# Transposing the convolution taps before they are combined, and a new order for the first pair of graph batches

### What is the reference?

```python
c = relu(bn1(conv1(h)))                    # 1x1 convolution, 128 to 128
x_conv = relu(bn2(conv2(c)) + h)           # 17 taps along the 128 nodes, padding 8
s = h @ w_se.T + b_se                      # 3 numbers per node
A = exp(-|s_n - s_m|^2) * adj              # edge weights
x_nmp = A @ relu(h @ w_msg.T + b_msg)      # messages, aggregated over neighbours
r = sigmoid(Wir [x_conv, x_nmp] + Whr h + b)
z = sigmoid(Wiz [x_conv, x_nmp] + Whz h + b)
n = tanh(Win [x_conv, x_nmp] + bin + r * (Whn h + bhn))
block = (1 - z) * n + z * h
```

### What was edited?

The tap weights are loaded on SyncE's queue (behind the messages' weights, ahead of x of pair 1 and the gate weights; adjacency comes last). TensorE transposes the 17 taps once, in five groups, ScalarE copies them to SBUF (`taps_out`), and all differences are formed there, on transposed taps that lie one after another. Their high and low parts are then read from SBUF by product (`SPLITS`, 13 steps), with no transposes in between; only conv1's matrix and the gates' nine are still transposed and split from PSUM. Both halves of pair 0 are normalized on VectorE. `edges` writes straight into `edge_m[k]`, and `masked_edges` multiplies in place. Pair 0's aggregates go to banks B_HN and B_N and wait for the last gate split; the lists of `first_pair()` are new on all engines. In `iteration`, `messages(t)` stands behind `g` and `g0`, and `adj_transposed` behind the results and the first `conv_out`. The weights of conv1 and messages and the vectors now lie in what becomes `edge_m[0]`; x of pairs 2 and 3 loads once the last split is done. In the three lists of `first_pair` below (ScalarE, VectorE, TensorE, in this order) the removed lines are left out.

```diff
+        edge_m = [sb(f"edge_m{k}", [N, GC]) for k in range(2)]
+        c1_nat, msg_nat = (edge_m[0][:, k * D:(k + 1) * D] for k in range(2))
+        vecs = edge_m[0][0:NVEC, 2 * D:3 * D]
...
+        TAP_GROUPS = (slice(1, 14, 4), slice(3, 16, 4), slice(2, 15, 4), slice(0, 13, 4), slice(16, 17))
+        TAP_BANKS = (B_HN, B_N, B_HN, B_N, B_HN)
+        GRU_PARTS = ((HH, B_N), (IH, B_HN), (IH + 3, B_N))
+        SPLITS = {"conv1": (CONV1, bank[B_N][:, 0:D].unsqueeze(1)),
+                  "g": (FIRST_MAT["g"], taps[:, 1:14:4, :]),
+                  "g0": (FIRST_MAT["g0"], g_d[:, 0:4, :]), "g1": (FIRST_MAT["g1"], g_d[:, 4:9, :])}
+        for f, name in enumerate(("a", "b")):
+            SPLITS[name] = (FIRST_MAT[name], f_first[f][:, 1:8:2, :])
+            SPLITS[name + "0"] = (FIRST_MAT[name + "0"], f_first[f][:, 0:9:2, :])
+            SPLITS[name + "1"] = (FIRST_MAT[name + "1"], f_d[f])
+        for i, (mat, at) in enumerate(GRU_PARTS):
+            SPLITS[f"gru{i}"] = (mat, bank[at][:, 0:3 * D].rearrange("p (m d) -> p m d", d=D))
+        SPLIT_ORDER = list(SPLITS)
+        def splits_until(name):
+            return SPLIT_ORDER.index(name) + 1
...
-            return ((B_CA, B_R, B_Z), (B_F1, B_R, B_Z))[t] if t < 2 else (B_HN, B_R, B_Z)
+            return ((B_CB, B_R, B_Z), (B_F1, B_CA, B_CB))[t] if t < 2 else (B_HN, B_R, B_Z)
+        def nmp_bank(t, k):
+            return bank[B_F[k]] if t else bank[(B_HN, B_N)[k]]
...
+            sp.dma_start(c2_nat, conv2_w.rearrange("o i k -> o (i k)")).then_inc(c2_in, 16)
+            load_x(1, 0)
+            load_x(1, 1)
+            sp.dma_start(hh_nat, w_hh.rearrange("(a o) i -> o a i", a=3)).then_inc(gruw_in, 16)
+            sp.dma_start(ih_nat, w_ih.rearrange("(a o) i -> o a i", a=3)).then_inc(gruw_in, 16)
             load_adj(0, 0)
             load_adj(0, 1)
...
+            sp.wait_ge(w_lo_ready, splits_until("gru2"))
+            for s in (2, 3):
                 for k in range(2):
                     load_x(s, k)
...
-            act.dma_start(c2_nat, conv2_w.rearrange("o i k -> o (i k)")).then_inc(c2_in, 16)
...
+            def weights_high(name):
+                mat, src = SPLITS[name]
...
+                act.activation(w_hi[:, mat:mat + src.shape[1], :], src, ACT.Copy).then_inc(w_hi_ready, 1)
+            def taps_out(c):
+                act.wait_ge(tapT_done, c + 1)
+                group = taps[:, TAP_GROUPS[c], :]
+                act.activation(group, bank[TAP_BANKS[c]][:, 0:group.shape[1] * D].rearrange("p (m d) -> p m d", d=D),
+                               ACT.Copy).then_inc(taps_ready, 1)
...
-                act.activation(edge, bank[dist_banks(t)[k]][:, :], ACT.Exp).then_inc(edge_ready, 1)
+                wait(act, nmp_done, 2 * (t - 1) + k + 1)
+                act.activation(edge_m[k][:, :], bank[dist_banks(t)[k]][:, :], ACT.Exp).then_inc(edge_ready, 1)
...
             def first_pair():
+                weights_high("conv1")
                 h_copies(0, 0)
                 h_copies(0, 1)
+                taps_out(0)
+                act.wait_ge(bn_chain, 7)
+                conv1_out(0, 0)
+                weights_high("g")
+                taps_out(1)
+                conv1_out(0, 1)
+                g_copies()
+                taps_out(2)
+                taps_out(3)
+                taps_out(4)
+                a1_high_sums(0)
+                weights_high("g0")
+                a1_high_phases(0)
+                weights_high("g1")
                 tap_copies()
                 last_tap_copy()
+                weights_high("a")
                 message_relu(0)
+                g_scaled(0)
+                weights_high("a0")
+                weights_high("a1")
+                weights_high("b")
                 dist_sides_out(0)
+                weights_high("b0")
                 edges(0, 0)
+                weights_high("b1")
                 edges(0, 1)
+                x_normed(1, 0)
+                weights_high("gru0")
+                weights_high("gru1")
+                x_normed(1, 1)
+                weights_high("gru2")
+                h_copies(1, 0)
+                conv_high(0, 0)
+                conv_high(0, 1)
                 nmp_high(0, 0)
                 nmp_high(0, 1)
                 h_copies(1, 1)
+                message_relu(1)
                 conv1_out(1, 0)
                 conv1_out(1, 1)
                 hh_n_half(0, 0)
                 dist_sides_out(1)
+                a1_high_sums(1)
                 gate_r(0, 0)
                 gate_z(0, 0)
                 edges(1, 0)
+                edges(1, 1)
                 gate_n(0, 0)
+                a1_high_phases(1)
+                hh_n_half(0, 1)
                 x_normed(2, 0)
+                x_normed(2, 1)
                 nmp_high(1, 0)
                 nmp_high(1, 1)
...
                 x_moments(0, GB, slice(0, GB))
                 x_stats(0, 1)
                 x_moments(1, PB, slice(GB, PB))
+                x_normed_first(0)
+                x_normed_first(1)
                 dve.wait_ge(msgT_done, 1)
                 dve.tensor_copy(w_ms[:, 0:D], bank[B_Z][:, D:2 * D]).then_inc(w_ms_ready, 1)
+                weights_low("conv1")
+                h_low(0, 0)
                 vector_columns()
+                h_low(0, 1)
+                norm_columns()
+                weights_low("g")
+                dve.wait_ge(dve_const, DVE_CONSTS)
+                phase_sums(0)
+                first_differences()
+                dve.wait_ge(bias_in, 32)
+                messages(0)
+                a1_low_sums(0)
+                weights_low("g0")
+                a1_low_phases(0)
+                weights_low("g1")
                 odd_differences(0)
+                weights_low("a")
                 second_differences(0)
+                common_part(0)
+                weights_low("a0")
+                weights_low("a1")
+                odd_differences(1)
+                residual(0, 0)
+                parity_part(0, 0)
+                weights_low("b")
+                x_stats(1, 0)
+                x_stats(1, 1)
+                x_moments(2, 2 * PB, slice(0, PB))
                 dist_sides(0)
+                second_differences(1)
+                conv_out(0, 0, 0)
+                conv_out(0, 0, 1)
+                weights_low("b0")
+                residual(0, 1)
                 adj_transposed(0, 0)
+                weights_low("b1")
+                parity_part(0, 1)
                 masked_edges(0, 0)
                 adj_transposed(0, 1)
                 masked_edges(0, 1)
+                weights_low("gru0")
+                weights_low("gru1")
+                weights_low("gru2")
+                conv_out(0, 1, 0)
+                conv_out(0, 1, 1)
+                h_low(1, 0)
+                conv_low(0, 0)
+                conv_low(0, 1)
                 nmp_low(0, 0)
                 nmp_low(0, 1)
                 h_low(1, 1)
                 messages(1)
+                dist_sides(1)
                 phase_sums(1)
                 x_stats(2, 0)
                 x_stats(2, 1)
                 x_moments(3, 3 * PB, slice(0, PB))
                 adj_transposed(1, 0)
                 n_hidden(0, 0)
                 n_argument(0, 0)
                 z_times_h(0, 0)
+                adj_transposed(1, 1)
+                z_times_n(0, 0)
+                gates_out(0, 0)
                 masked_edges(1, 0)
                 masked_edges(1, 1)
+                a1_low_sums(1)
+                a1_low_phases(1)
                 nmp_low(1, 0)
                 nmp_low(1, 1)
...
                 if ahead:
                     phase_sums(t)
                 parity_part(s, 0)
-                if ahead:
-                    adj_transposed(t, 0)
-                    adj_transposed(t, 1)
                 result(s - 1, 0, OUT_BANKS[0])
                 result(s - 1, 1, OUT_BANKS[1])
                 conv_out(s, 0, 0)
                 conv_out(s, 0, 1)
                 if ahead:
+                    adj_transposed(t, 0)
+                    adj_transposed(t, 1)
                     masked_edges(t, 0)
                     masked_edges(t, 1)
                 parity_part(s, 1)
...
-                        pe.wait_ge(edge_ready, 2)
+                        pe.wait_ge(b_added, 1)
+                        pe.wait_ge(convf_ready, 4)
...
+                if t == 0:
+                    pe.wait_ge(w_lo_ready, splits_until("gru2"))
                 for b in range(GB):
-                    m = pe.matmul(by_graph(bank[B_F[k]])[:, b], ms_b[:, k * GB + b, 0:D],
+                    m = pe.matmul(by_graph(nmp_bank(t, k))[:, b], ms_b[:, k * GB + b, 0:D],
...
             def first_pair():
                 pe.wait_ge(const_set, 4)
                 keep_warm(8)
+                conv1_transpose()
                 pe.wait_ge(msgw_in, 16)
                 pe.transpose(bank[B_Z][:, D:2 * D], msg_nat[:, :], ident[:, :]).then_inc(msgT_done, 1)
+                h_transposes(0, 0)
```

(31 more changed lines are left out.)

350 lines of the change are left out of this document (103 added, 247 removed).

### What does the profiler show before the change?

The page is one execution under the profiler, slowest core; times in us unless marked ns, Lnnn a source line. Parts: engine busy times, 40 slices in busy tenths (PEclk is TensorE's granted clock), DMA queues, the critical chain, the costliest instruction groups (busy, mean ns, idle before and its releaser), DMA issues.

```text
span 341.4 us, 5929 instructions
## 1 busy us (share of the span) xinstructions
PE 300.5 (88%) x2053; PEld 273.4 (80%) x2053; DVE 257.9 (76%) x612; ACT 182.6 (53%) x331; POOL 22.1 (6%) x33
## 2 busy tenths in 40 slices
PE   4496958866899999999999999999999999999970
PEld 4385947755789888998899889988998899899870
DVE  5588865497689968996898689877988696856353
ACT  1566417465753685458545864496539752720330
POOL 6200020012000200020002000200010000000000
PEclk9996996999999999999999999999999999999996
DMA  7980900215505730483029301931093002001001
GB/s 227 207 160 9 223 16 2 76 50 131 115 2 120 162 89 4 95 175 100 2 66 196 110 2 35 208 98 31 12 218 82 0 2 60 5 0 35 29 4 59
DMA packets 28321, 27.46 MB, mean 80 GB/s; under 512 B 2532, under 2 KB 19956, under 8 KB 28164
## 3 DMA queue, kind: packets, MB, share of 16 engines
q1 hardware_dynamic: 27392, 25.63, 32.9%
q10 hardware_dynamic: 740, 1.38, 1.2%
q0 software_dynamic: 160, 0.07, 0.4%
HBM read 22.88 MB, written 4.19 MB: 79 GB/s over the span
## 4 chain that ended last, share of the span: by engine, by line
PE 67%; issue 20%; ACT 5%; DMA 2%; DVE 2%; POOL 2%; SPq 1%; DVEq 0%; ACTq 0%; POOLq 0%
PE bank L994 19%; PE bank L995 19%; PE bank L996 19%; PE bank L1096 4%; PE bank L1065 2%; PE bank L1156 2%; DMA msg_nat<-in_L_gnn_w_msg 2%; ACT h_hi L382 2%; ACT h_f L381 1%; POOL rstd L319 1%; PE bank L1088 1%; ACT x_norm L383 1%; PE bank L1043 1%; SPq L251 0%; DVE place L757 0%
## 5 line engine op out<-in xcount | busy, mean ns | idle before, releaser
L994 PE MATMUL bank<-a_hi,w_hi 128*128 128x248 f32 (+2 forms) x328 | 96.3, 294 | 1.7 <-issue 1.0
L995 PE MATMUL bank<-a_lo,w_hi 128*128 128x248 f32 (+2 forms) x328 | 92.3, 281 | 0.0
L996 PE MATMUL bank<-a_hi,w_lo 128*128 128x248 f32 (+2 forms) x328 | 92.3, 281 | 0.0
L994 PEld LDWEIGHTS bank<-a_hi,w_hi 128*128 128x128 f32 x328 | 63.3, 193 | 3.2 <-issue 2.6
L995 PEld LDWEIGHTS bank<-a_lo,w_hi 128*128 128x128 f32 x328 | 63.4, 193 | 0.6
L996 PEld LDWEIGHTS bank<-a_hi,w_lo 128*128 128x128 f32 x328 | 63.1, 193 | 0.0
L994 PE MATMUL bank<-h_hi,w_hi 128*128 128x512 f32 (+1 forms) x66 | 27.0, 409 | 6.6 <-ACT place L450 2.6
L319 POOL TENSOR_TENSOR rstd<-var_eps,halves 128x8 f32<-128x8 f32 (+1 forms) x9 | 14.8, 1642 | 228.7 <-DVE var_eps L605 228.7
L390 ACT ACTIVATE a_f<-bank,bn_shift,bn_scale 128x512 f32<-128x512 f32 x16 | 12.5, 779 | 29.6 <-PE bank L996 29.5
L995 PE MATMUL bank<-h_lo,w_hi 128*128 128x512 f32 (+1 forms) x66 | 25.9, 393 | 0.0
L996 PE MATMUL bank<-h_hi,w_lo 128*128 128x512 f32 (+1 forms) x66 | 25.9, 393 | 0.0
(11 more groups left out here) (141 smaller groups left out, 664.2 us busy)
## 6 DMA issues: line engine op xcount, KB each, us to landing
adj_in<-in_adj SPq DMA_DIRECT2D x64, 256.0 KB, 6.1
place<-in_x SPq DMA_DIRECT2D x32, 64.0 KB, 2.0
out<-x_slot SPq DMA_DIRECT2D x32, 64.0 KB
out<-place SPq DMA_DIRECT2D x32, 64.0 KB
x_slot<-in_x SPq DMA_DIRECT2D x28, 64.0 KB, 2.4
place<-in_L_gnn_conv_w ACTq DMA_DIRECT2D x1, 1088.0 KB, 6.4
place<-in_L_gnn_w_ih SPq DMA_DIRECT2D x1, 384.0 KB, 12.8
x_slot<-in_x ACTq DMA_DIRECT2D x4, 64.0 KB, 2.5
```

What stands on the lines that cost most here:

```text
L994: pe.matmul(out, w_hi[:, mat, :], hi, start=start, stop=False)
L995: pe.matmul(out, w_hi[:, mat, :], lo, start=False, stop=False)
L996: final = pe.matmul(out, w_lo[:, mat, :], hi, start=False, stop=stop)
```

### How fast was the old version?

| | |
|---|---|
| runs (us) | 341.25, 345.27, 345.34; median 345.27 |
| the profiled execution | 343.25 us, span 341.4 us, mean granted TensorE clock 0.972 |
| busy, share of the span | TensorE 88%, its weight loads 80%, VectorE 76%, ScalarE 53%, GpSimd 6% |
| chain that ended last | TensorE 67%, issue 20%, ScalarE 5%, DMA 2%, VectorE 2% |

### Faster or slower?

The edit saved 4.5% of the run time.

The changed kernel takes 329.03 us (median of 4 runs, 327.82 to 329.32) against 344.61 (4 runs, one more than above, 341.25 to 345.34): a ratio of 0.9545, 95% interval 0.9511 to 0.9579. It is **faster**; the forecast was 330. The profiled execution took 329.03 us with a span of 327.2.

A forecast was written before the change was run, and what follows sets the result against it. The first pair's chain of hand-overs bounds what can be gained: 15.4 us from the new lists less 2 for hand-overs gives 13.4, iterations 0; 343.25 - 13.4 - 0 = 329.9, so 330 us, range 324 to 338.

The forecast's parts named there:

- The bound: Only the first pair has time to give, as a chain of hand-overs with no engine full: 13.4 us gained.
- the signs named in advance: Right if h transposes near 9 us, `g` 23, `b0` 43, first gate product 59, iteration 1 76, iterations 35.2.
- Stage 1 and 2: Span start to product `g`: earlier weights, h transposes at 9.1, vectors 10.9, `g` at 23.0 instead of 30.13 us.
- Stage 3: From `g` at 23 to the third gate split at 50.7 us: every engine waits for VectorE's list.
- Stages 4 and 5: Aggregates from 50.7; ScalarE's second h copies to 55.1; first gate product 58.7; iteration 1 at 74.4 us before hand-overs.
- the 2 us taken back for hand-overs: First pair: some 25 hand-overs counted as zero, at 0.05 to 0.1 us each, reduce the gain to 13.4 us.
- the walk's 74.4: Start of iteration 1 by the stage sums, against 89.85 us before: 15.4 us earlier, before hand-overs are taken off.
- The clock: Idle stretches near 36 to 42 us let `b0` and `b1` run slow: 2.5 us, all but about 0.5 hidden.
- the slower rival: TensorE never leaves the lower clock between `g` and iteration 1: 350.5 us, chance 0.06.
- The iterations: Moving `messages` gains 0.6 us, moved adjacency transposes cost 0.65 at the aggregate: net 0, bounds -3.6 to +9 over six.
- Masks in time (326): Rival: in the iterations the mask is done in time, so they also keep 0.6 us: 326, chance 0.13.
- The late first pair: Rival: tap weights land 2 to 4 us late, or the clock falls: 5 to 9 us gained, 334 to 338, chance 0.13.

The follow-up runs named there:

- the experiment on the queue: Changed kernel with the tap weights issued from ScalarE's queue again, ahead of the last vector: 329.27 us, ratio 0.9592.
- the early moments: Changed kernel with VectorE's moments of pair 1 moved from 36.9 to 39.3 us to about 16.4, ahead of `weights_low("g")`: 325.61 us, ratio 0.9487.
- the strided taps: Changed kernel with the transposed tap weights stored 17 elements apart again, so copies, differences and splits run strided: 330.03 us, ratio 0.9639.
- the four periods above: Iteration periods: kernel before 35.16 us; `messages` moved alone 35.00 (run 327.3); adjacency transposes moved alone 35.93 (run 333.28); both, the changed kernel, 35.03.
- the one with extra products before: Changed kernel with ten small unread products in each of TensorE's two idle stretches around the distance sides' transposes: 328.29 us, ratio 0.9554.

### Why was the prediction right?

**The bound.** Right: the gain is the first pair's, 12.94 of 14.2 us of span, forecast 13.4. Of the signs named in advance, the h transposes (9.15), iteration 1 (76.91) and the iterations' wait at the first aggregate, with none at the messages, came as said; `g`, `b0` and the first gate product came about 2 us late (24.92, 45.32, 61.10). How much of the gain is due to transposing the taps first, and how much to the new lists, no run separated: of the parts of the change only the stride, the queue of the taps and the moves in the iterations were undone alone.

**Stage 1 and 2.** h transposes 9.15 (forecast 9.1) and the weights' landing were right. `g` came at 24.92, not 23.0: the failing step is the vectors', taken as landed by 10.9; they arrived at 12.7 in this execution, by the wait ahead of their transpose (the profile shows no landing, but VectorE's copy, the other thing waited for, had ended at 10.55). Elsewhere they came sooner (10.99 to 11.44, still 0.5 to 0.9 behind that copy), and `g` stood at 23.2 to 24.1. The taps landed at 3.53 + 8.2 = 11.7, not 9.9, just where TensorE wanted them (11.8).

By "DMA: Bandwidth & Descriptors" of the Trainium skill (section "Issuing engines are not separate DMA queues") I had worked out 10.1 us for the messages' weights; they were used at 6.15, so the conclusion that a change of queue saves only issue time did not hold for them (the taps were also issued 0.9 us later). That transfers of all issuing engines share the same DMA engines agrees with the experiment on the queue: 64 KB took 7.1 and 8.4 us beside 1088 KB from another queue.

**Stage 3.** Forecast 27.7 us from `g` to the aggregates, measured 28.56. VectorE's list as the bound is shown by the early moments (2.4 us out of it, 2.4 gained) and by the strided taps (1.56 more in it, 1.57 lost by the distance sides).

**Stages 4 and 5.** From the aggregates to the first gate product 8.0 forecast, 7.62 measured, with the wait for ScalarE's second copies in its place (2.32); from there to iteration 1 15.7 and 15.81. That iteration 1 came near the forecast 76 is in part luck: the 2 us taken back for hand-overs stood for the 1.9 of the vectors and little else. Where the vectors came sooner, with the same code up to there, iteration 1 began at 75.11, 0.7 behind the walk's 74.4.

**The clock.** Granted 0.50 to 0.55 from 40 to 50.5 us, so `b0` ran at half pace, as assumed though also named as a sign of being wrong; the price was at most 0.7 instead of 0.5. From 53 to 77 us it was 1.00, so the slower rival had nothing. What I did not see is that the old 3.6-us wait had cost 2.6 us more through the clock: removing it was worth more than its row.

**The iterations.** Forecast 0; measured 35.16 to 35.03 from the second on and 36.46 to 35.56 for the first, 1.3 in all. The waits were right: none at the messages, 0.52 at the first aggregate. The two terms, -0.6 and +0.65, were not two separate prices: `messages` moved alone gave -0.16, the transposes moved alone +0.77, both together -0.13 (the four periods above). That they cancel was right. What the sum implied beside it, that the iterations would keep the 0.6 with the transposes left in the old place, was wrong: there TensorE waits for conv_out.

**Rivals.** Masks in time (326) is what one transpose ahead of conv_out makes of it. The late first pair was there in part, 0.9 to 1.8 us of transfers by `g`.

### What carries over to other kernels?

In a chain of hand-written lists, walk the new lists with durations of the old trace; where one engine is busy throughout a stretch (VectorE, 55.58 of 66.91), whatever was taken out of its list came back in full (2.4 for 2.4), and whatever was put in was paid (1.57 for 1.56). Fill an idle gap with what fits it: one 1.1-us transpose into 1.02 us of idle time saved 0.76 an iteration, two moved the wait elsewhere. Follow a removed wait to the end of the passage: 2.0 us off the wait for the copies of h were 0.4 by iteration 1. Before two moves are called a gain and a loss that cancel, time each alone. When a stall goes, look at the clock of the stretch behind it too.

### What did the runs show of the hardware?

- After a wait of 3.6 us on TensorE, which ended at 51.87, the stretch from 50 to 63 us had a mean granted clock of 0.74; without it 1.00. After the same wait of 2.32 us the granted clock was 1.00 in the changed kernel and 0.71 in the one with extra products before (54 to 58 us): the last wait alone does not tell.
- A stride of 17 elements: VectorE's 128x1024 difference 2.00 against 1.22 us. ScalarE's copy of 128x512 out of a bank, written with the stride: 1.10 against 0.62 us.
- Landing times differ between executions of the same start: the vectors' transpose, which waits for them, at 10.99 to 12.73 us, and 9.0 instead of 7.0 us for the messages' weights. That is as large as several of the steps argued about here.
